# Rows of masked places made by ScalarE instead of VectorE, in a four-layer graph kernel

## The chip, the cores and the metric

The kernel runs on one core of a Trainium2 chip. The metric is the device time of one execution in microseconds (us). Three runs of the kernel before gave 1955.43, 1953.70 and 1954.86 us, median 1954.86.

## What is computed

Eight images (counted from 0), each with 1024 nodes of 128 features and a 1024x1024 adjacency of zeros and ones (int32), pass through four graph layers. Each layer works on `h = max(layernorm(x), 0)` and adds its result to `x`:

```
layer 1: for each node, the max over the features of its first 25 neighbours (lowest numbers),
         zero joins the max if it has 25 or fewer; out = relu([h, agg] @ W + b)
layer 2: graph attention, e = leaky_relu(src_i + dst_j, 0.2), masked by adj, softmax, times Wh
layer 3: h' = h W + b; e = q k^T / sqrt(128), leaky_relu, masked by adj, softmax, relu(a h')
layer 4: as layer 2, with 8 heads of 16 features
```

The adjacency is used as a mask in layers 2 to 4, and in layer 1 to find the first 25 neighbours.

## The kernel before

Each engine has a program of its own, in an order written out by hand, and they meet by semaphores. A row here is one tile of the adjacency: 128 nodes by 1024 places, so an image has eight rows, t = 0 to 7. `mask_row` (line 1063, VectorE) reads a row of `adj_sb` (int32) and writes `nmask`: 0 where there is an edge, -FAR (-2048) where there is none, in bfloat16. Three things read it:

- the search for neighbours in layer 1: `segment_tops` (line 1074) makes the row of the mask, then `score = nmask + pri` (line 1072, `pri` falls from 1024 with the place), then takes the eight largest of each of eight segments (MAX8, line 1085, eight instructions);
- TensorE's transposes into `mask_ps` (line 861), which ScalarE turns into `mask_t` of zeros and ones (line 610), for layers 2 and 4;
- the scores of layer 3: after q k^T (line 902) a product with a scaled identity adds -1e9 at masked places (line 903).

The loop `attention(b, ...)` on each engine holds layers 2 to 4 of image b, and parts of layer 1 for the next images are laid between them. Rows 4 to 7 of the search of image b+1 (`run_second`) stand on VectorE in the second layer of image b, behind `combine1(b, t)` for t = 0, 2, 4, 6. Rows 0 to 3 of image b+2 (`run_first`) stand in its third layer, behind `combine2` in the passes t = 2, 3, 5 and 6; in pass 3 two small `next_shift` (line 1051) stand ahead of it, which wait for ScalarE's `next_deviation` (lines 521 and 524), which ScalarE does in its pass t = 4. The last two images have no image b+2, and the last has no b+1. The buffers `nmask` and `idx` are double, by the parity of the image.

In the second layer TensorE makes for each t 48 products into `ps_a` (line 886), ScalarE copies them to `o1` (line 635), and `combine1` (lines 1333, 1336, 1338) scales them and adds them to x; the copy of t waits for `combine1` of t-2. In the third layer each pass runs: scores (TensorE), relu (ScalarE, line 661), leaky relu's sum and the row's max (VectorE, line 1348) and its negative (line 1352), exp (ScalarE, line 654), transposes (TensorE, line 921), copy (ScalarE, line 670), products with h' (TensorE, line 932), `combine2` (VectorE, lines 1358 to 1363). ScalarE's order in a pass t is exp of t-1, relu of t, copy of t-1.

SyncE loads the adjacency two rows at a time into `adj_sb`, which holds four rows; a load waits by `nmask_ready` until the rows that were there have been read (line 333). Before the loops a first part runs the search for images 0 and 1 and the gathers of image 0: POOL issues 13 indirect DMAs per row (line 428), and they begin when VectorE has the first four rows' indices.

Of the kernel before, what the change touches and what calls it, by code (L numbers as in the profile page):

```python
# [5 lines left out]
BF16 = mybir.dt.bfloat16  # L6
# [7 lines left out]
P = 128  # L14
# [25 lines left out]
def graph_layers_kernel(nc, x, adj, w0, b0, w1, w1_t, a1, ww_t, wb, wb_b, qw_t, qb, kw_t, kb, w3, a3, out):  # L40
# [19 lines left out]
    with ExitStack() as ctx:  # L60
# [26 lines left out]
        eps_sb = sb("eps_sb", [P, 1])  # L87
        pri = sb("pri", [P, N], F16)
# [46 lines left out]
        nmask = sb("nmask", [P, 2, T, N], BF16)  # L135
# [95 lines left out]
        nmask_ready = sem("nmask_ready")  # L231
# [76 lines left out]
        def _(sp):  # L308
# [19 lines left out]
            def load_adj_half(nb, f, first=False):  # L328

                for q in (2 * f, 2 * f + 1):  # L330
                    if not first:

                        sp.wait_ge(nmask_ready, nb * T + 2 * q - 2)
                        sp.sem_inc(requests_begun, 1)
                    load_adj(nb, q)
# [60 lines left out]
        def _(pool):  # L396
# [4 lines left out]
            pool.memset(eps_sb[:, :], EPS).then_inc(consts, 1)  # L401
            pool.memset(nothing[:, :], 0.0).then_inc(consts, 1)
# [6 lines left out]
            pool.wait_ge(consts, 10)  # L409
# [104 lines left out]
        def _(act):  # L514
# [91 lines left out]

            def turn_mask(b, j):

                act.wait_ge(mask_turned, b * T + j + 1)
                act.activation(mask_t[:, j, :], mask_ps[j % 2], ACT.Identity, bias=ones[:, 0:1], scale=1.0 / FAR)\  # L610
                    .then_inc(mask_t_ready, 1)

            def attention(b, has_next, has_far):
# [14 lines left out]
                if has_next:  # L628
                    next_turn_features(b + 1)
                for t in range(T):  # L630
                    act.wait_ge(out1_done, b * T + t + 1)
                    if t >= 2:

                        act.wait_ge(x2_ready, b * T + t - 1)
                    act.activation(o1[:, t % 2, :], ps_a[:, t % 2, 0:2 * (C + 1)], ACT.Copy)\  # L635
                        .then_inc(o1_ready, 1)
                    if t == 5:
                        layer_deviation(b, 1, 0)
                    if t == 6:
                        layer_norm(b, 1, 0)  # L640
# [10 lines left out]
                for t in range(T + 1):  # L651
# [14 lines left out]
                    if t:  # L666
                        act.wait_ge(probs_turned, b * T + t)
                        if t > 2:
                            act.wait_ge(out2_done, b * T + t - 2)
                        act.activation(p_t[(t - 1) % 2], wide_a, ACT.Copy).then_inc(probs_t_ready, 1)  # L670
                    if has_next and t == 6:
                        turn_chosen(b + 1)
# [39 lines left out]
            act.wait_ge(consts, 12)  # L712
            act.wait_ge(weights_in, N_WEIGHTS)
            for f in range(2):
                next_deviation(0, f)
                next_norm(0, f, True)
            next_turn_features(0)
            for f in range(2):
                next_deviation(1, f)
                next_norm(1, f, False)  # L720
            turn_chosen(0)
            for f in range(2):
                next_turn(0, f)
                layer_deviation(0, 0, f)
                layer_norm(0, 0, f)
# [4 lines left out]
            with act.Fori(0, B - 2) as b:  # L730
                attention(b, True, True)
            attention(B - 2, True, False)
            attention(B - 1, False, False)


        @block.tensor
        def _(pe):
# [117 lines left out]
            def turn_mask(b, parity, j):  # L855
                if j >= 2:
                    pe.wait_ge(mask_t_ready, b * T + j - 1)
                for t in range(T):
                    if j == 0:
                        pe.wait_ge(nmask_ready, b * T + t + 1)  # L860
                    last = pe.transpose(mask_ps[j % 2][:, rows(t)], nmask[:, parity, t, rows(j)], identb[:, :])
                last.then_inc(mask_turned, 1)

            def attention(b, parity, has_next, has_far):
# [31 lines left out]
                for t in range(T + 2):  # L896
                    if t < T:
                        if t >= 2:
                            pe.wait_ge(masked_ready, b * T + t - 1)
                        for f in range(2):  # L900
                            o, c = wide_e[t % 2][:, f * 512:f * 512 + 512], slice(f * 512, f * 512 + 512)
                            pe.matmul(o, q_t[:, rows(t)], k_t[:, c], start=True, stop=False)  # L902
                            last = pe.matmul(o, ident_big[:, :], nmask[:, parity, t, c], start=False, stop=True)  # L903
# [94 lines left out]
            pe.wait_ge(consts, 12)  # L998
# [38 lines left out]
        def _(dve):  # L1037
# [25 lines left out]
            def mask_row(nb, parity, t, own):  # L1063

                if t % 2 == 0:
                    dve.wait_ge(adj_loaded[t // 2], nb * 16 + 16)
                dve.tensor_scalar(nmask[:, parity, t, :], adj_sb[:, t % HALF, :], 0.0, -FAR, ALU.is_equal, ALU.mult)\
                    .then_inc(nmask_ready, 1)

            def score_of(parity, t):  # L1070

                return dve.tensor_tensor(score[:, :], nmask[:, parity, t, :], pri[:, :], ALU.add)  # L1072

            def segment_tops(nb, parity, own, t):

                mask_row(nb, parity, t, own)
# [3 lines left out]
                dve.wait_ge(nmask_ready, nb * T + t + 1)  # L1080
# [455 lines left out]
            dve.wait_ge(consts, 12)  # L1536
# [12 lines left out]
            dve.tensor_scalar(ident_big[:, :], ident[:, :], MASKED / FAR, None, ALU.mult).then_inc(sv, 1)  # L1549
# [94 lines left out]
```

## Time and profile before

| what | us |
|---|---|
| median of three runs | 1954.86 |
| the profiled execution | 1950.62 |
| its span | 1948.7 |
| TensorE matmul busy | 1364.6 |
| VectorE busy | 1423.3 |
| ScalarE busy | 1128.9 |
| GpSimd busy | 1000.2 |

The span runs from the first instruction to the last. No engine is busy for more than 73% of it: the engines take turns in waiting for one another, and what matters is which of them is waited for in each stretch. The mean granted TensorE clock was 0.877 of full speed.

### The profile page before, as it was taken

The page shows a single profiled execution, that of the slowest core. Times are in us where ns is not written, and L with a number is a line of the kernel's source. Part 1 is how long each engine was busy: PE and PEld are TensorE (multiplying, and loading weights), DVE is VectorE, ACT ScalarE, POOL GpSimd, SP SyncE. Part 2 cuts the span into 40 slices and gives each one's busy share as a digit, 9 for nine tenths or more (in the row PEclk, how much of TensorE's full clock was granted, in tenths as well). Part 3 has the DMA queues.
Part 4 walks back from the last instruction along what each step waited for, and adds up shares of the span by engine and source line. Part 5 has one row for each costly group of instructions (what it writes and reads, how often), then busy time and mean ns, then how long its engine had stood idle before and what let it go on. Part 6 is the DMA issues. An engine that isn't in the chain of part 4 may idle for free.

```text
span 1948.7 us, 35437 instructions
## 1 busy us (share of the span) xinstructions
PE 1364.6 (70%) x12963; PEld 1057.9 (54%) x12995; DVE 1423.3 (73%) x4142; ACT 1128.9 (58%) x1545; POOL 1000.2 (51%) x960
## 2 busy tenths in 40 slices
PE   0002677796769677796769678696769778787876
PEld 0001455575557566576557566576457566665654
DVE  6722587879678787889678787888778875884466
ACT  1100435884569635884569735784559735983686
POOL 2777747636675447636575447636575447300000
PEclk9999789897889788897889788897889889897988
DMA  4434225213251124203251124213251114100000
GB/s 160 118 83 53 47 84 84 65 20 97 53 104 37 42 83 87 62 22 82 66 105 38 42 82 70 77 24 80 67 105 39 28 42 53 26 12 2 1 1 12
DMA packets 73924, 114.65 MB, mean 59 GB/s; under 512 B 16724, under 2 KB 50647, under 8 KB 73687
## 3 DMA queue, kind: packets, MB, share of 16 engines
q0 software_dynamic: 29696, 60.88, 18.3%
q1 hardware_dynamic: 43990, 50.95, 7.9%
q8 instruction: 108, 1.77, 0.4%
q14 instruction: 130, 1.06, 0.2%
HBM read 103.37 MB, written 8.39 MB: 57 GB/s over the span
## 4 chain that ended last, share of the span: by engine, by line
PE 43%; DVE 24%; ACT 17%; issue 10%; POOL 4%; DMA 0%; SPq 0%; DVEq 0%; POOLq 0%; ACTq 0%; another core or an unknown queue 0%
PE ps_a L969 8%; PE ps_e L821 7%; ACT pos L604 6%; PE ps_m L932 5%; PE ps_m L957 4%; DVE best_in L1085 4%; POOL gathered L428 4%; PE ps_e L902 3%; ACT vp_sb L590 3%; PE ps_a L921 3%; DVE gathered L1188 2%; ACT h L531 2%; PE ps_a L886 2%; PE ps_a L832 2%; DVE score L1072 2%
## 5 line engine op out<-in xcount | busy, mean ns | idle before, releaser
L428 POOL DMA_INDIRECT gathered<-feature_table,idx x832 | 868.7, 1044 | 473.1 <-issue 247.3
L604 ACT ACTIVATE pos<-ps_e,big_dst 128x1024 bf16<-128x1024 f32 x552 | 564.9, 1196 | 18.1 <-DVE pos L1309 12.7
L1301 DVE TENSOR_TENSOR pos<-pos,mask_t 128x1024 bf16<-128x1024 bf16 x512 | 330.2, 688 | 23.3 <-ACT pos L604 22.6
L886 PE MATMUL ps_a<-vp_sb,pos 128*128 128x129 bf16 x3072 | 211.0, 234 | 63.5 <-DVE pos L1322 44.7
L422 POOL TENSOR_TENSOR all_out<-all_out,recip 128x1024 f32<-128x1024 f32 x8 | 15.4, 1929 | 436.1 <-DVE recip L1399 436.1
L886 PEld LDWEIGHTS ps_a<-vp_sb,pos 128*128 128x128 bf16 x3072 | 194.6, 104 | 81.5 <-DVE pos L1322 60.6
L969 PEld LDWEIGHTS ps_a<-vp_sb,pos 128*128 128x128 bf16 x4096 | 215.1, 104 | 30.9 <-DVE pos L1301 17.3
L969 PE MATMUL ps_a<-vp_sb,pos 128*128 128x102 bf16 x4096 | 230.3, 220 | 0.0
L1188 DVE TENSOR_TENSOR gathered<-gathered 128x128 f32<-128x128 f32 (+2 forms) x256 | 128.3, 522 | 59.5 <-DMA gathered<-feature_table,idx 55.1
L932 PE MATMUL ps_m<-pos 128*128 128x128 f32 x1024 | 140.2, 296 | 9.8 <-DVE xres L1363 9.8
L821 PE MATMUL ps_e<-h_t,src_bc 128*128 128x512 f32 x288 | 141.4, 614 | 0.0
L932 PEld LDWEIGHTS ps_m<-pos 128*128 128x128 f32 x1024 | 134.8, 212 | 11.1 <-issue 11.1
L902 PE MATMUL ps_e<-v_sb 128*128 128x512 f32 x256 | 132.1, 597 | 11.3 <-ACT v_sb L650 9.6
L1348 DVE CUSTOM_DVE_ANT_0 pos<-ps_e,pos 128x1024 f32<-128x1024 f32 x64 | 77.8, 1215 | 81.1 <-ACT pos L661 78.5
L957 PE MATMUL ps_m<-vp_sb,mask_t 128*128 128x136 bf16 x1536 | 116.2, 233 | 17.2 <-DVE vp_sb L1294 17.2
L957 PEld LDWEIGHTS ps_m<-vp_sb,mask_t 128*128 128x128 bf16 x1536 | 106.6, 100 | 23.8 <-DVE vp_sb L1294 23.8
L635 ACT ACTIVATE o<-ps_a 128x258 f32<-128x258 f32 x64 | 24.5, 384 | 157.1 <-PE ps_a L886 157.1
L428 POOL DMA_INDIRECT over_rows<-feature_table,over_idx x96 | 95.8, 998 | 34.5 <-issue 34.5
L921 PE MATMUL ps_a<-ident,pos 128*128 128x128 f32 x512 | 77.4, 300 | 50.5 <-ACT pos L654 50.4
L1085 DVE MAX8 best_in<-score 128x8 f16<-128x128 f16 x512 | 105.3, 278 | 2.2
L921 PEld LDWEIGHTS ps_a<-ident,pos 128*128 128x128 f32 x512 | 63.5, 153 | 75.3 <-ACT pos L654 69.2
L661 ACT ACTIVATE pos<-ps_e 128x1024 f32<-128x1024 f32 x64 | 65.2, 1018 | 64.7 <-PE ps_e L903 64.7
(174 smaller groups left out, 2234.0 us busy)
## 6 DMA issues: line engine op xcount, KB each, us to landing
adj_sb<-in_adj SPq DMA_DIRECT2D x32, 1024.0 KB, 5.7
gathered<-feature_table,idx POOLq DMA_INDIRECT x832
xin<-in_x SPq DMA_DIRECT2D x8, 512.0 KB, 5.2
x<-in_x SPq DMA_DIRECT2D x8, 512.0 KB, 4.0
feature_table<-h SPq DMA_DIRECT2D x8, 512.0 KB, 6.7
out_x<-xres SPq DMA_DIRECT2D x8, 512.0 KB
over_rows<-feature_table,over_idx POOLq DMA_INDIRECT x96, 4.9
w_sb<-in_w SPq DMA_DIRECT2D x1, 128.0 KB
```

What stands on the lines that cost most here:

```text
L428: pool.indirect_dma_start(out=out, out_offset=None, in_=tables[parity], in_offset=bass.IndirectOffsetOnAxis(ap=index, axis=0)).then_inc(do ...
L604: act.activation(pos[:, head % 2, j, :], wide_e[head % 2 if g else 1], ACT.Relu, bias=big_dst[:, j, head:head + 1], scale=STEEP).then_inc( ...
L821: last = pe.matmul(o[:, f * 512:f * 512 + 512], lhs, rhs[:, f * 512:f * 512 + 512], start=True, stop=True)
L886: last = pe.matmul(o, pos[:, part, j, rows(t)], vp[0][:, j, 0, k, part * W:part * W + W], start=(n == 0), stop=(n == 3 * T - 1))
L902: pe.matmul(o, q_t[:, rows(t)], k_t[:, c], start=True, stop=False)
L921: last = pe.transpose(tiles_a[:, j, :], e_sb[u % 2][:, rows(j)], ident[:, :])
L932: last = pe.matmul(ps_m[:, 0:C], p_t[u % 2][:, rows(j)], hp[:, j, :], start=(j == 0), stop=(j == T - 1))
L957: last = pe.matmul(ps_m[:, at:at + HEADS * W], mask_t[:, j, rows(t)], vp[1][:, j, :, k, W:2 * W], start=(n == 0), stop=(n == 3 * T - 1))
L969: last = pe.matmul(tiles_a[:, t, 0:6 * W], pos[:, head % 2, j, rows(t)], vp[1][:, j, head, :, :].rearrange("p k w -> p (k w)"), start=Fals ...
L1085: last = dve.max(best_in[:, t % HALF, 8 * g:8 * g + 8], score[:, width * g:width * g + width])
L1188: return dve.tensor_tensor(out, a, b, ALU.max)
L1301: dve.tensor_tensor(here, here, mask_t[:, j, :], ALU.min).then_inc(pos_ready, 1)
```

## The change

The row of masked places is made by ScalarE as `relu(-FAR * adj + FAR)`, so `far` is +FAR where there is no edge and 0 where there is one. `mask_row` and its instruction go from VectorE. Signs turn with it: the score is `pri - far`, the scale of `mask_t` is -1/FAR, and that of the scaled identity is negative. ScalarE gets `far_row` at: one row (HALF, which is 4) ahead of the copies of the second layer, rows 5, 6, 7 behind the copies of t = 0, 2, 4; and in the third layer rows 0 to 3 of image b+2 behind the copies `p_t` in passes 1, 2, 4 and 5, in pass 4 ahead of `next_deviation`. ScalarE's loop now holds two images, by parity, where it held one. A constant `far_sb` is set by POOL.

```diff
-        nmask = sb("nmask", [P, 2, T, N], BF16)
+        far = sb("far", [P, 2, T, N], BF16)
...
-                        sp.wait_ge(nmask_ready, nb * T + 2 * q - 2)
+                        sp.wait_ge(far_ready, nb * T + 2 * q - 2)
...
+            pool.memset(far_sb[:, :], FAR).then_inc(consts, 1)
...
+            def far_row(nb, parity, t):
+                if t % 2 == 0:
+                    act.wait_ge(adj_loaded[t // 2], nb * 16 + 16)
+                act.activation(far[:, parity, t, :], adj_sb[:, t % HALF, :], ACT.Relu, bias=far_sb[:, 0:1], scale=-FAR)\
+                    .then_inc(far_ready, 1)
...
-                act.activation(mask_t[:, j, :], mask_ps[j % 2], ACT.Identity, bias=ones[:, 0:1], scale=1.0 / FAR)\
+                act.activation(mask_t[:, j, :], mask_ps[j % 2], ACT.Identity, bias=ones[:, 0:1], scale=-1.0 / FAR)\
...
                 if has_next:
                     next_turn_features(b + 1)
+                    far_row(b + 1, 1 - parity, HALF)
...
+                    if has_next and t in (0, 2, 4):
+                        far_row(b + 1, 1 - parity, HALF + 1 + t // 2)
...
+                    if has_far and t in (1, 2, 4, 5):
+                        far_row(b + 2, parity, (1, 2, 4, 5).index(t))
...
             for f in range(2):
                 next_deviation(0, f)
                 next_norm(0, f, True)
+            for t in range(HALF):
+                far_row(0, 0, t)
             next_turn_features(0)
+            for t in range(HALF, T):
+                far_row(0, 0, t)
...
             turn_chosen(0)
+            for t in range(HALF):
+                far_row(1, 1, t)
...
-            with act.Fori(0, B - 2) as b:
-                attention(b, True, True)
-            attention(B - 2, True, False)
-            attention(B - 1, False, False)
+            with act.Fori(0, B - 3, 2) as even:
+                for parity in range(2):
+                    attention(even + parity, parity, True, True)
+            attention(B - 2, 0, True, False)
+            attention(B - 1, 1, False, False)
...
-                        pe.wait_ge(nmask_ready, b * T + t + 1)
-                    last = pe.transpose(mask_ps[j % 2][:, rows(t)], nmask[:, parity, t, rows(j)], identb[:, :])
+                        pe.wait_ge(far_ready, b * T + t + 1)
+                    last = pe.transpose(mask_ps[j % 2][:, rows(t)], far[:, parity, t, rows(j)], identb[:, :])
...
-            def mask_row(nb, parity, t, own):
-                if t % 2 == 0:
-                    dve.wait_ge(adj_loaded[t // 2], nb * 16 + 16)
-                dve.tensor_scalar(nmask[:, parity, t, :], adj_sb[:, t % HALF, :], 0.0, -FAR, ALU.is_equal, ALU.mult)\
-                    .then_inc(nmask_ready, 1)
...
-                return dve.tensor_tensor(score[:, :], nmask[:, parity, t, :], pri[:, :], ALU.add)
+                return dve.tensor_tensor(score[:, :], pri[:, :], far[:, parity, t, :], ALU.subtract)
...
-                mask_row(nb, parity, t, own)
                 if own.value:
                     dve.wait_ge(v_next, own.value)
-                dve.wait_ge(nmask_ready, nb * T + t + 1)
+                dve.wait_ge(far_ready, nb * T + t + 1)
```

## Rows read from the trace of the kernel before

**Rows 1.** Chain of waits from 886 us: start, us, what ran on it.
```profile
902.79 0.69 DVE nmask L1067
...
932.56 5.83 PE ps_e L821 x8
...
962.95 0.70 DVE nmask L1067
...
1037.41 1.78 PE ps_e L821 x4
```

**Rows 2.** Timeline, VectorE, second layer of image 3: start, duration, engine, line, operation, count, [idle before].
```profile
901.90 0.35 DVE L1333 SCALAR_TENSOR_TENSOR o_tot<-o,beta 128x129 f32<-128x129 f32 x1 [1.39 <-ACT o L635]
...
903.51 0.69 DVE L1072 TENSOR_TENSOR score<-nmask,pri 128x1024 f16<-128x1024 bf16 x1
...
905.80 0.33 DVE L1333 SCALAR_TENSOR_TENSOR o_tot<-o,beta 128x129 f32<-128x129 f32 x1
...
925.88 0.33 DVE L1333 SCALAR_TENSOR_TENSOR o_tot<-o,beta 128x129 f32<-128x129 f32 x1
```

**Rows 3.** Timeline, VectorE, second layer of the last image, 7.
```profile
1768.50 0.35 DVE L1333 SCALAR_TENSOR_TENSOR o_tot<-o,beta 128x129 f32<-128x129 f32 x1 [3.62 <-ACT o L635]
...
1788.42 0.35 DVE L1333 SCALAR_TENSOR_TENSOR o_tot<-o,beta 128x129 f32<-128x129 f32 x1 [1.78 <-ACT o L635]
```

**Rows 4.** Timeline, ScalarE, second layer of image 3.
```profile
890.09 5.13 ACT L604 ACTIVATE pos<-ps_e,big_dst 128x1024 bf16<-128x1024 f32 x5 [1.56 <-DVE pos L1309]
...
904.83 0.39 ACT L635 ACTIVATE o<-ps_a 128x258 f32<-128x258 f32 x1 [3.05 <-PE ps_a L886]
...
907.56 0.39 ACT L635 ACTIVATE o<-ps_a 128x258 f32<-128x258 f32 x1 [2.34 <-PE ps_a L886]
```

**Rows 5.** Groups of instructions by shape: count | busy us, mean ns | idle before.
```profile
L654 ACT ACTIVATE pos<-pos,neg_max 128x1024 f32<-128x1024 f32 x64 | 73.2, 1144 | 47.1 <-DVE neg_max L1352 47.1
...
L1067 DVE TENSOR_SCALAR nmask<-adj_sb 128x1024 bf16<-128x1024 int32 x64 | 44.3, 692 | 0.0
```

**Rows 6.** Timeline, ScalarE, third layer of image 3.
```profile
948.64 1.15 ACT L654 ACTIVATE pos<-pos,neg_max 128x1024 f32<-128x1024 f32 x1 [0.46 <-DVE neg_max L1352]
...
960.97 1.02 ACT L670 ACTIVATE pos<-ps_a 128x1024 f32<-128x1024 f32 x1
...
962.32 0.28 ACT L521 ACTIVATE n_rstd<-n_mv,eps_sb 128x4 f32<-128x4 f32 x1
...
967.39 1.15 ACT L654 ACTIVATE pos<-pos,neg_max 128x1024 f32<-128x1024 f32 x1 [4.56 <-DVE neg_max L1352]
```

**Rows 7.** Timeline, VectorE, third layer of image 3.
```profile
953.43 0.29 DVE L1363 SCALAR_TENSOR_TENSOR xres<-o,xres 128x128 f32<-128x128 f32 x1
...
962.87 0.16 DVE L1051 SCALAR_TENSOR_TENSOR n_shift<-n_mv,n_rstd 128x4 f32<-128x4 f32 x1 [0.22 <-ACT n_rstd L524]
...
962.95 0.69 DVE L1067 TENSOR_SCALAR nmask<-adj_sb 128x1024 bf16<-128x1024 int32 x1
...
965.95 1.20 DVE L1348 CUSTOM_DVE_ANT_0 pos<-ps_e,pos 128x1024 f32<-128x1024 f32 x1
...
996.04 0.29 DVE L1363 SCALAR_TENSOR_TENSOR xres<-o,xres 128x128 f32<-128x128 f32 x1
```

**Rows 8.** Timeline, VectorE, third layer of image 6.
```profile
1612.28 0.29 DVE L1363 SCALAR_TENSOR_TENSOR xres<-o,xres 128x128 f32<-128x128 f32 x1
...
1644.39 0.29 DVE L1363 SCALAR_TENSOR_TENSOR xres<-o,xres 128x128 f32<-128x128 f32 x1
```

**Rows 9.** Stretch of 2 us: busy and count of each engine, granted clock, DMA share, GB/s.
```profile
926.00:928.00 2.00, 0.00 (x0) 0.00 (x0) 1.86 (x11) 0.00 (x0) 0.00 (x0) 0.50 1.01 410
```

**Rows 10.** Timeline, ScalarE, before the first image.
```profile
16.52 1.65 ACT L531 ACTIVATE h<-xin,n_shift,n_rstd 128x128 f32<-128x128 f32 x4 [0.29 <-DVE n_shift L1051]
```

**Rows 11.** Timeline, VectorE, before the first image.
```profile
16.34 0.69 DVE L1067 TENSOR_SCALAR nmask<-adj_sb 128x1024 bf16<-128x1024 int32 x1
...
17.13 0.69 DVE L1072 TENSOR_TENSOR score<-nmask,pri 128x1024 f16<-128x1024 bf16 x1
```

More of the change, by code:

```diff
@@ L87, in graph_layers_kernel @@
         eps_sb = sb("eps_sb", [P, 1])
+        far_sb = sb("far_sb", [P, 1])
         pri = sb("pri", [P, N], F16)
@@ L229, in graph_layers_kernel @@
         v_next = sem("v_next")
-        nmask_ready = sem("nmask_ready")
+        far_ready = sem("far_ready")
         mask_turned = sem("mask_turned")
@@ L408, in _ @@
                       allow_small_or_imprecise_dtypes=True).then_inc(consts, 1)
-            pool.wait_ge(consts, 10)
+            pool.wait_ge(consts, 11)
             pool.affine_select(out=before[:, :], in_=ones_h[:, :], compare_op=ALU.is_gt, fill=0.0,
@@ L605, in ramps, with attention @@
                                    bias=big_dst[:, j, head:head + 1], scale=STEEP).then_inc(ramp_ready, 1)
+            def far_row(nb, parity, t):
[3 more added lines that the diff above has]
+                    .then_inc(far_ready, 1)
             def turn_mask(b, j):
                 act.wait_ge(mask_turned, b * T + j + 1)
-                act.activation(mask_t[:, j, :], mask_ps[j % 2], ACT.Identity, bias=ones[:, 0:1], scale=1.0 / FAR)\
+                act.activation(mask_t[:, j, :], mask_ps[j % 2], ACT.Identity, bias=ones[:, 0:1], scale=-1.0 / FAR)\
                     .then_inc(mask_t_ready, 1)
-            def attention(b, has_next, has_far):
+            def attention(b, parity, has_next, has_far):
                 nonlocal own
@@ L711, in _ @@
             own = Own()
-            act.wait_ge(consts, 12)
+            act.wait_ge(consts, 13)
             act.wait_ge(weights_in, N_WEIGHTS)
@@ L902, in attention @@
                             pe.matmul(o, q_t[:, rows(t)], k_t[:, c], start=True, stop=False)
-                            last = pe.matmul(o, ident_big[:, :], nmask[:, parity, t, c], start=False, stop=True)
+                            last = pe.matmul(o, ident_big[:, :], far[:, parity, t, c], start=False, stop=True)
                         last.then_inc(scores_done, 1)
@@ L996, in attention @@
                     project(b + 1, 0)
-            pe.wait_ge(consts, 12)
+            pe.wait_ge(consts, 13)
             pe.wait_ge(weights_in, N_WEIGHTS)
@@ L1535, in _ @@
             ch = None
-            dve.wait_ge(consts, 12)
+            dve.wait_ge(consts, 13)
             nxt0 = Own()
@@ L1548, in _ @@
             dve.tensor_copy(identb[:, :], ident[:, :]).then_inc(sv, 1)
-            dve.tensor_scalar(ident_big[:, :], ident[:, :], MASKED / FAR, None, ALU.mult).then_inc(sv, 1)
+            dve.tensor_scalar(ident_big[:, :], ident[:, :], -MASKED / FAR, None, ALU.mult).then_inc(sv, 1)
             for k in range(2):
```

## The prediction

> **What bounds the kernel now.** No engine is busy for three quarters of the span, so the page's busy shares decide nothing. I read the chain of waits first. It names the making of a mask row on VectorE (line 1067): once behind `combine1` in the second layer at 902.79, and once in the third at 962.95 [rows 1]. The same pattern stands in the other images. In the second layer all four mask rows of an image are in the chain; of the four in the third layer only that of pass 3 is.
>
> Then I read the timelines of that image. In the second layer VectorE's work from the first `combine1` (901.90) to the last (925.88) takes 23.98 us, and the rows show no idle time ahead of the later ones, where the first one waited 1.39 us for ScalarE's copy [rows 2]. The last image is a control: it has no search on VectorE, and the same eight `combine1` take 1788.42 - 1768.50 = 19.92 us, each waiting for a copy [rows 3]. So with the search VectorE is the bound, and without it TensorE's products are. The floor lies 4.06 us under today's stretch.
>
> In the third layer of image 3 the first to the last `combine2` take 996.04 - 953.43 = 42.61 us [rows 7], in image 6, which has no search of first rows, 32.11 us [rows 8]. There the engines hand each pass round, and no single one is the bound.
>
> **The change, part by part.**
>
> *Second layer, what VectorE loses.* The step from a mask row to its score is 903.51 - 902.79 = 0.72 us [rows 1, 2]. Four of them stand between the first and the last `combine1`: 4 x 0.72 = 2.88 us. 23.98 - 2.88 = 21.10 us, still above the floor of 19.92, so nearly all of it counts. The first step of image 3 can't give all: the copy of t = 1 starts at 904.83 and takes 0.39, so with some 0.1 us for the handover `combine1` can't start before 905.3, where 905.80 - 0.72 would be 905.08 [rows 2, 4]. That leaves about 2.6 us. Images with an earlier second copy give up to 2.88. I take 2.7 us. It holds for the seven images that have a next one: 7 x 2.7 = 18.9 us. What is late next is VectorE again, by its remaining 21 us.
>
> *Second layer, what ScalarE gains in work.* No row shows ScalarE reading int32 from SBUF. The nearest are exp from SBUF, 1144 ns mean [rows 5], and five consecutive ramps in 5.13 us, 1.03 us from start to start, also relu with a bias column [rows 4]. I take 1.14 us for one alone and 1.03 in a row. Bounds: 0.39 us, which the copy of a quarter of the elements takes [rows 4], and twice 1.03, if int32 were read at half the rate.
> Only a page has a price for such an instruction: the Trainium skill, ScalarE: Activation LUTs, section on what ACT_TABLE_LOAD costs, gives 280 ns plus 0.833 ns per element with a bias column, 1133 ns here, and says nothing of int32; the sum would be the same by it.
> Three rows lie behind copies. A copy and a row take 0.39 + 1.03 = 1.42 us, and the copies come 907.56 - 904.83 = 2.73 us apart with 2.34 idle [rows 4]. They hide in that idle time, and would up to 2.3 us each. The fourth row lies in the wait ahead of the first copy. Cost nothing. Uncovered, each would be 1.03 us on the copies, and TensorE waits for these two tiles later.
>
> *Third layer, passes 1 and 2.* ScalarE's row in pass 1 goes where it idled 0.46 us ahead of an exp [rows 6], so that exp is 1.03 - 0.46 = 0.57 us later, and TensorE's transposes and all that it has behind them (in order) about 0.4 to 0.57. In pass 2 another 1.03 us stands ahead of the next exp. Against it VectorE's search in pass 2 is 0.72 us shorter, so the row maximum of pass 3 comes about when it does now. Taken on: 0.4 us of delay in TensorE's order and so in the copy of pass 4.
>
> *Third layer, pass 4.* This is where it costs. ScalarE's new row stands between its copy (960.97) and `next_deviation` (962.32), and VectorE's `next_shift` (962.87) waits for that with all of its queue behind it: search, row maximum (965.95), and through this ScalarE's exp (967.39, idle 4.56 us before) [rows 6, 7]. So `next_shift` is 0.4 + 1.03 = 1.43 us later, the search behind it 0.72 shorter, the row maximum 0.7 us later. From there relu, scores, transposes and copies all come 0.7 later.
>
> *Third layer, passes 5 and 6.* ScalarE's row in pass 5 delays an exp by about 1 us; the transposes that need it stand behind the scores of the next pass on TensorE, which come later. VectorE's two shorter searches there are not in the chain. Nothing.
> Sum of the third layer: +0.7 us, in the six images that have one after next: +4.2 us. Bounds from the rows: -0.72 x 4 = -2.9 us per image if VectorE alone counted, 4 x 1.03 = +4.1 us if ScalarE alone did. The value is nearer to the middle since the chain names both engines here.
>
> *The waits that move.* ScalarE now waits for the loads of the adjacency, with copies and exps queued behind. Rows 4 to 7 of an image are loaded an image ahead. Rows 0 to 3 of the one after next are loaded once the rows before them are read, now at t = 0 and 4 of the second layer, earlier than before; from the last `combine1` to pass 1 it is 948.64 - 925.88 = 23 us [rows 2, 6]. Nobody waits. SyncE's queue keeps its order.
>
> *Signs, constant, ScalarE's loop of two images.* Same shapes and types for score, transposes, products: nothing. At the loop's end ScalarE waits for TensorE anyway.
>
> *First part.* The first score begins at 17.13 now, with a step of 17.13 - 16.34 = 0.79 us for its mask row [rows 11]. ScalarE ends its norms at 16.52 + 1.65 = 18.17 [rows 10] and the row at about 19.25: 2.1 us later. The next three rows save 3 x 0.79 = 2.4. The gathers begin 0.2 us earlier, and all behind them.
>
> *Sum.* -18.9 + 4.2 - 0.2 = -14.9 us. The profiled execution took 1950.62 us (span 1948.7), so 1935.7 for one like it; it lies 4.2 us under the median of the runs, 1954.86, from which the predicted time is 1940.0 us.
>
> **The rivals.**
>
> *A, slower: ScalarE is the bound of the third layer.* All four of its rows lie on the path, the exps being late by each, and VectorE's gain there is hidden: 6 x 4.1 = +24.7, and 24.7 - 18.9 - 0.2 = +5.6 us, 1960.5. It decides from 18.9 / 6 = 3.15 us per image. For it: the idle of only 0.46 us ahead of an exp, and the fixed order of its queue. Against: 4.56 us of idle ahead of the exp of pass 4 [rows 6], and that two rows of four meet transposes that are late anyway.
>
> *B, faster: the third layer gains too.* The one mask row in the chain goes and ScalarE's four are covered: 6 x -0.72 = -4.3; -23.4 in all, 1931.5. For it: that row in the chain [rows 1]. Against: what VectorE waits for ahead of it is ScalarE [rows 7].
>
> *C, the clock.* While TensorE waits for the end of the second layer its granted clock is 0.50, the lower of its levels [rows 9], and the eight products that follow take 5.83 us where four take 1.78 at the higher one [rows 1]. With 2.7 us less of waiting the clock might stay up: 5.83 - 3.56 = 2.3 us more in seven images, 1924. Against: at 926, where it is 0.50, TensorE would still be waiting.
> The Trainium skill, TensorE: Matmul & The Clock Gate, Part 1, says that the clock has two levels and follows how busy TensorE has been of late; by that a shorter wait can keep it up.
>
> *D, it does less than it says.* An int32 row costs twice as much, or copies come late behind the rows and half of the second layer's gain is lost. The first adds about 1 us to each third layer, 1946; the second gives 9.5 back, 1949.5.
>
> **How the numbers follow.** Forecast 0.62, A 0.08, B 0.14, C 0.04, D 0.12. The range of 1931 to 1952 takes in B and D and the forecast's own spread (third layer -0.7 to +2 us per image); outside are C and A. A change of 0.2% (3.9 us) can be told from none: faster 0.84 (forecast, B, C, half of D and a little more), same 0.08, slower 0.08.
>
> **What would show it.** Right: the stretch from first to last `combine1` is 21.1 to 21.4 us in images 0 to 6 and 19.9 in image 7; ScalarE's rows take 1.1 us; `next_shift` in the third layer waits over 1 us longer; that layer takes 43.3 us in images 0 to 5 and 32.1 in image 6. Wrong: a second layer still at 24 us, a third over 45.8 (A) or under 42 (B), or a granted clock of 1.0 at the end of the second layer (C).

## The result, and the profile after

The changed kernel takes 1928.4 us (median of 4 runs, 1927.9 to 1931.7), the kernel before 1955.1 in the runs beside it: a ratio of 0.986, interval 0.985 to 0.987, so 26.7 us less. The forecast was 1940.0, the range ended at 1931. The direction was right and the size was not: the gain is nearly twice the 14.9 us of the sum.

The profiled execution of after took 1928.75 us with a span of 1926.7, so the traces differ by 22.0 us. The busy times on the page of after:

```profile
PE 1354.8 (70%) x12963; PEld 1049.7 (54%) x12995; DVE 1382.4 (72%) x4078; ACT 1194.5 (62%) x1609; POOL 999.0 (52%) x961
```

VectorE lost 64 operations, ScalarE gained 64. TensorE's 12963 matmuls are those of before, and yet they took 1354.8 us for 1364.6.

VectorE in the second layer of image 3, after:

```profile
893.22 0.35 DVE L1347 SCALAR_TENSOR_TENSOR o_tot<-o,beta 128x129 f32<-128x129 f32 x1 [1.40 <-ACT o L645]
...
894.10 0.68 DVE L1087 TENSOR_TENSOR score<-pri,far 128x1024 f16<-128x1024 f16 x1
...
914.47 0.33 DVE L1347 SCALAR_TENSOR_TENSOR o_tot<-o,beta 128x129 f32<-128x129 f32 x1
```

First to last `combine1` is 914.47 - 893.22 = 21.25 us where it was 23.98 [rows 2]. In the seven images with a search it is 21.1 to 21.3. The control has not moved, 1766.13 - 1746.30 = 19.83 us against 19.92 [rows 3]:

```profile
1746.30 0.35 DVE L1347 SCALAR_TENSOR_TENSOR o_tot<-o,beta 128x129 f32<-128x129 f32 x1 [3.62 <-ACT o L645]
...
1766.13 0.35 DVE L1347 SCALAR_TENSOR_TENSOR o_tot<-o,beta 128x129 f32<-128x129 f32 x1 [1.78 <-ACT o L645]
```

ScalarE in the same layer. Its rows (L613) take 1.14 us and hide behind the copies (L645), which still find it idle:

```profile
892.71 0.39 ACT L645 ACTIVATE o<-ps_a 128x258 f32<-128x258 f32 x1 [4.18 <-PE ps_a L908]
892.99 1.14 ACT L613 ACTIVATE far<-adj_sb,far_sb 128x1024 bf16<-128x1024 int32 x1
896.11 0.39 ACT L645 ACTIVATE o<-ps_a 128x258 f32<-128x258 f32 x1 [1.98 <-PE ps_a L908]
```

The third layer, pass 4, ScalarE. Here the new row (950.55) stands ahead of `next_deviation`, as foreseen:

```profile
949.64 1.02 ACT L682 ACTIVATE pos<-ps_a 128x1024 f32<-128x1024 f32 x1
950.55 1.15 ACT L613 ACTIVATE far<-adj_sb,far_sb 128x1024 bf16<-128x1024 int32 x1
951.59 0.30 ACT L523 ACTIVATE n_rstd<-n_mv,eps_sb 128x4 f32<-128x4 f32 x1
...
956.39 1.15 ACT L666 ACTIVATE pos<-pos,neg_max 128x1024 f32<-128x1024 f32 x1 [3.85 <-DVE neg_max L1366]
```

and VectorE, which waits for it 4.70 us where it waited 3.60:

```profile
952.15 0.16 DVE L1073 SCALAR_TENSOR_TENSOR n_shift<-n_mv,n_rstd 128x4 f32<-128x4 f32 x1 [4.70 <-ACT n_rstd L526]
...
954.96 1.21 DVE L1362 CUSTOM_DVE_ANT_0 pos<-ps_e,pos 128x1024 f32<-128x1024 f32 x1
```

From the first relu of the layer to this exp it took 967.39 - 942.03 = 25.36 us before [rows 6] and takes 956.39 - 930.25 = 26.14 now: 0.8 us later, in six images. The chain of waits of after names both, the row on ScalarE and the score on VectorE, and ahead of them ScalarE's row of pass 1 and the eight q and k products (TensorE's products that make q and k for the third layer, 5.46 us for 5.83 [rows 1]):

```profile
921.15 5.46 PE ps_e L843 x8
...
936.29 0.59 ACT far L613
...
949.64 1.02 ACT pos L682
950.66 1.03 ACT far L613
952.67 0.70 DVE score L1087
```

So the terms that were worked out came about. What came on top shows when image 3 is cut in four: second layer (first to last `combine1`), from there to the first relu of the third layer, third layer to the last `combine2`, and from there to the first `combine1` of the next image. The columns are length, then for each engine its busy time and count, the granted clock, DMA share and GB/s. Before:

```profile
901.90:925.88 23.98, 20.36 (x336) 19.79 (x333) 22.94 (x80) 4.62 (x13) 12.98 (x13) 0.93 0.34 88
925.88:942.03 16.15, 9.32 (x19) 4.20 (x21) 12.95 (x85) 5.34 (x10) 3.74 (x4) 0.66 0.30 100
942.03:996.04 54.01, 44.89 (x276) 34.73 (x277) 37.12 (x120) 33.23 (x52) 40.99 (x41) 0.91 0.45 69
996.04:1123.90 127.86, 96.40 (x994) 74.17 (x994) 103.81 (x233) 97.59 (x118) 68.29 (x62) 0.84 0.22 53
```

After:

```profile
893.22:914.47 21.25, 19.86 (x335) 19.45 (x333) 20.28 (x77) 7.60 (x16) 12.96 (x13) 0.98 0.53 142
914.47:930.25 15.78, 8.96 (x19) 4.06 (x21) 12.95 (x85) 5.35 (x11) 3.38 (x4) 0.78 0.15 42
930.25:983.96 53.71, 43.79 (x276) 33.62 (x277) 34.64 (x116) 37.17 (x56) 39.68 (x40) 0.94 0.43 63
983.96:1111.68 127.72, 96.42 (x994) 74.16 (x995) 103.92 (x233) 98.84 (x120) 69.84 (x63) 0.84 0.23 56
```

The second stretch is 0.4 us shorter with no edit in it. The third should be 0.8 longer and is 0.3 shorter. In both the granted clock is higher, and TensorE does the same number of matmuls in less time. The fourth, at 0.84 in both, is the same to within 0.1 us. Image 3 is 222.00 - 218.46 = 3.5 us shorter, where the terms give -2.7 + 0.8 = -1.9. Images 1 to 6 are all 3.3 to 3.6 us shorter; image 0 is so by 0.5 only, and its third layer is 1.3 us longer.

The loads of the adjacency also lie elsewhere now (DMA share 0.30 before and 0.15 after in the second stretch). They are not what shortens it: VectorE and ScalarE are busy for as long in both (12.95, and 5.34 and 5.35 us), and only TensorE for less (9.32 and 8.96). Experiments 1 and 4 bear on this too.

Summed over the trace: second layers -19.5 (-19.4 in the seven, -0.1 in the control); third layers by the later exp +4.7 (6 x 0.79); the part before the first `combine1` -1.3; together -16.1. The rest, some -6, is in stretches without an edit: -1.0 from second layer to first relu, -4.9 in the third layers, -0.1 in the fourth layers and the end. The medians lie 4.7 us further apart than the traces; 4.5 of it is that the first trace of before is an execution that much below the median beside it.

### The profile page after: what moved, and what is told of

It is laid out like the page before. It is cut to its first block, busy times and chain, and to the rows that moved or that the text cites. A ratio compares the mean times of both kernels' runs of the same rounds, so it can differ in the third digit from the quotient of the medians.

```text
span 1926.7 us, 35420 instructions
## 1 busy us (share of the span) xinstructions
PE 1354.8 (70%) x12963; PEld 1049.7 (54%) x12995; DVE 1382.4 (72%) x4078; ACT 1194.5 (62%) x1609; POOL 999.0 (52%) x961
## 3 DMA queue, kind: packets, MB, share of 16 engines
q0 software_dynamic: 29696, 60.88, 18.9%
## 4 chain that ended last, share of the span: by engine, by line
PE 46%; DVE 20%; ACT 18%; issue 10%; POOL 4%; DMA 0%; SPq 0%; DVEq 0%; POOLq 0%; ACTq 0%; another core or an unknown queue 0%
PE ps_a L991 8%; PE ps_e L843 7%; ACT pos L606 6%; PE ps_m L954 5%; PE ps_m L979 4%; PE ps_e L924 4%; POOL gathered L430 4%; PE ps_a L908 3%; ACT vp_sb L592 3%; DVE best_in L1099 3%; PE ps_a L943 3%; ACT h L533 3%; DVE gathered L1202 2%; PE ps_a L854 2%; PE ps_a L828 1%
## 5 line engine op out<-in xcount | busy, mean ns | idle before, releaser
L645 ACT ACTIVATE o<-ps_a 128x258 f32<-128x258 f32 x64 | 24.6, 384 | 127.6 <-PE ps_a L908 125.2
```

## The experiments

Theory 1: the terms hold as worked out, some -15 us, and the rest is TensorE's clock, which spends less time at its lower level because of where its waits now fall. Theory 2: more was taken off the path than was counted, and the gain is as large with the clock kept up. Where an expectation sets another theory against the first, it says which.

**1. Both kernels with the clock kept up.** TensorE gets products that nobody reads (a "fill") in four of its long waits: ahead of the two halves of the turn behind the second layer (a turn is TensorE's transposes of the normed features for the next layer), ahead of the transposes of passes 4 and 7 of the third, and ahead of the second half of the turn behind the third. They are 74 in each of the images 0 to 5, and 50 in the last two, which have none in the third layer. Cut from the edit:

```
+ def fill(o, n):
+     for _ in range(n):
+         pe.matmul(o, identb[:, :], mask_t[:, 0, 0:o.shape[-1]], start=True, stop=True)
...
+ fill(ps_e[:, 0, :], (9, 23)[f])   # ahead of turn(b, 1, f)
...
+ if has_far and t in (5, 8):
+     pe.wait_ge(probs_t_ready, b * T + t - 1)
+     fill(ps_a[:, 0, :], 16 if t == 5 else 8)
...
+ fill(ps_e[:, 0, :], 18)           # ahead of turn(b, 2, 1)
```

The kernel before with it:

> The kernel before, with bf16 products that nobody reads laid into TensorE's four longest waits of each image (16 in pass 4 of the third layer's wait, 8 in its last wait, 32 around the turns at the end of the second layer, 18 at the end of the third), about 16 us of them, all shorter than the wait they fill. Theory 1 (the clock): the changed kernel gained more than its second layer because TensorE's lower clock level fell elsewhere; here the clock stays at 1.00 through these stretches, the eight products behind the second layer take 3.6 us where they took 5.8, the transposes and products of pass 4 about 3.0 where they took 5.4; some 4 us per image, 1925 us. Theory 2 (the schedule): the clock is not in the chain, the time stays within 5 us of 1955, or rises by what the products stick out of the waits.

The changed kernel with it:

> The changed kernel with the same products in the same places. Theory 1 (the clock): with the clock held up on both sides only the instruction counts are left, 2.7 us less in seven second layers and 0.7 more in six third layers: 15 us under the kernel before with the same products. Theory 2 (the schedule): ScalarE's rows shorten the third layer itself, and the distance is 22 to 27 us as without the products.

Measured: before 1906.3 us (ratio 0.976 [0.975, 0.977]), after 1886.6 (0.966 [0.965, 0.968]). The products alone bring 46.7 us to the kernel before, where theory 1 expected 30 (1925 us): the cause was right, its size missed by 19 us. The lower level costs that kernel more than all of this change brings. A product takes 3.62 / 16 = 0.23 us and ends before the exp that TensorE waits for; the q and k products, 5.8 us before [rows 1], take 3.7:

```profile
912.02 3.70 PE L821 MATMUL ps_e<-h_t,qk_w 128*128 128x512 f32 x8 [0.69 <-ACT h_t L569]
...
942.26 3.62 PE L858 MATMUL ps_a<-mask_t,identb 128*128 128x512 bf16 x16
946.31 1.09 PE L930 MATMUL ps_a<-ident,pos 128*128 128x128 f32 x8 [0.43 <-ACT pos L654]
```

The distance between the two kernels is 19.7 us, between the theories. Image 3, before with fill, then after with fill, the first three of the four stretches:

```profile
881.81:905.79 23.98, 23.04 (x351) 20.91 (x350) 22.94 (x81) 4.62 (x13) 12.98 (x13) 0.99 0.34 86
905.79:919.37 13.58, 10.45 (x37) 4.58 (x36) 11.35 (x81) 5.34 (x10) 1.77 (x2) 1.00 0.33 114
919.37:972.08 52.71, 47.70 (x305) 34.50 (x304) 38.34 (x126) 33.23 (x52) 40.22 (x42) 0.97 0.45 67
```

```profile
876.39:897.47 21.08, 21.08 (x343) 20.06 (x342) 20.18 (x77) 7.61 (x16) 12.81 (x13) 0.99 0.55 142
897.47:911.26 13.79, 11.90 (x47) 5.50 (x45) 11.56 (x81) 5.35 (x11) 1.89 (x2) 1.00 0.15 45
911.26:963.06 51.80, 46.15 (x305) 32.96 (x304) 35.74 (x121) 37.16 (x56) 38.99 (x40) 1.00 0.44 66
```

The second layer is 23.98 and 21.08 us with the clock up, as without: that term is the engines' own. With 1.00 in both, the second stretch is no longer shorter in after (13.79 against 13.58). That holds though the DMA shares there (0.33 and 0.15) still differ. The third layer to the exp of pass 4 is 25.4 to 25.7 us before and 26.3 to 26.6 after: the +0.8 too stays. And it stays to the end of the layer. Image 5 has the clock at 1.00 in all of its third layer in both kernels; before with fill, then after with fill:

```profile
1347.90:1398.80 50.90, 46.05 (x305) 32.94 (x304) 36.87 (x121) 33.22 (x52) 38.22 (x39) 1.00 0.44 63
```

```profile
1331.01:1382.83 51.82, 46.15 (x305) 32.97 (x304) 35.77 (x121) 37.17 (x56) 38.95 (x40) 1.00 0.44 62
```

With the clock up ScalarE's rows cost 0.9 us per third layer; without the fill the same layer is 0.3 us shorter in after than in before. But the clock wasn't up everywhere in before with fill: 0.97 in the third layer of image 3. Over all images the first three stretches hold 24 us at 0.50 there and 8 in after (length times the share at 0.50). 16 us at half speed cost at most 8, which could cover what is above 15; against it the fourth layers of after with fill took 5.2 us more in all. Theory 2's range is not reached, and theory 1 holds stretch by stretch better than in the total.

**2. The parts alone, and the kernel before again.** The rows of masked places for tiles 4 to 7 (second layer) on ScalarE, those for 0 to 3 made on VectorE as before; and the other way round, both in the loop over images only.

```
+ dve.tensor_scalar(far[:, parity, t, :], adj_sb[:, t % HALF, :], 0.0, FAR, ALU.is_equal, ALU.mult)
- far_row(b + 2, parity, (1, 2, 4, 5).index(t))      # second part alone
- far_row(b + 1, 1 - parity, HALF)                   # third part alone
- far_row(b + 1, 1 - parity, HALF + 1 + t // 2)      # third part alone
```

> The changed kernel, but in the loop over images the mask rows of the third layer (rows 0 to 3) are made by VectorE again, with positive sign; only rows 4 to 7, in the second layer, are ScalarE's. Theory 1 (the clock): second layer 21.2 us, that is -18.9 us, give or take what the clock adds or takes at the places where it falls; exps of the third layer start as in the kernel before, up to the exp of pass 4 25.4 us after the first relu. About 1936. Theory 2 (the schedule): the third layer's part of the gain (0.75 us in five images, and what the medians show beyond the trace, 8 us in all) is missing, and the time is 1936 to 1940 with a third layer of 42.6 us in every image.

> The changed kernel, but rows 4 to 7 in the second layer are made by VectorE again; only rows 0 to 3, in the third layer, are ScalarE's. Theory 1 (the clock): the exp of pass 4 starts 0.7 to 0.8 us later after the first relu than in the kernel before (26.1 us for 25.4); 4 us slower by that alone, and the clock may add or take a few us: 1950 to 1962. Theory 2 (the schedule): third layer of 41.9 us, 3 to 8 us faster than the kernel before, 1947 to 1952.

> The kernel before, unchanged, for a second trace of it. The first trace is of an execution of 1950.6 us, 4.5 us under the median. Theory 1 (the clock): the trace shows the same durations between events where TensorE's clock is high throughout, and other ones where it falls or rises (behind the second layer, pass 4, last pass of the third layer, fourth layer), which add up to the difference in time. Theory 2 (the schedule): every image is the same as in the first trace to 0.1 us, and the difference lies ahead of the first image or in the start.

Measured: the second layer's part alone 1929.8 us (0.988 [0.987, 0.990]), -23.2 against the runs beside it; the third's alone 1951.6 (0.999 [0.998, 1.000]), -1.4. The first has 25.36 us to the exp of pass 4, as before, the second 26.15, as after: the 0.8 us come with the rows in the third layer and with nothing else. And yet that part costs no time as a whole, and the other brings more than its 19 us: 1929.8 lies 6 us under what both theories gave it (1936, and 1936 to 1940), while 1951.6 lies in both ranges and does not tell them apart. Before again took 1953.7 (1.001 [1.000, 1.002]); in its second trace images 2 to 5 are those of the first, the part ahead of the first `combine1` is 1.8 us longer, image 0 0.9 longer and image 1 0.4 shorter. So the stages of before are a property of the kernel from image 2 on, and of the two expectations the second, that the difference lies in the start, came nearer.

**3. The parts alone, with the fill.**

> Mask rows of the third layer on VectorE, those of the second on ScalarE, with TensorE's waits filled as before. Theory 1 (the clock): the third layer's rows on ScalarE cost 0.79 us in six images, so this is 4.7 us faster than the changed kernel with the same products (1886.6), near 1882, though without the products it was 1.4 us slower than the changed kernel. Theory 2 (the schedule): it is 1 to 4 us slower, 1888 to 1891, as without the products.

> The kernel with ScalarE's rows in the third layer only, and with products that nobody reads in TensorE's four long waits. If only the counts and the clock act: second layer 23.97 us in seven images, the exp of pass 4 some 0.7 to 0.8 us later behind the first relu than in the kernel before with the same products, so +4.7 us in six images over it (1906.3), 1911, and whatever else differs lies in the fourth layer and the start of an image, where single images may be 1.5 to 7 us apart. If ScalarE's rows gain something not yet seen, the third layer is shorter than 39.5 us.

Measured: 1896.5 (0.971 [0.969, 0.972]) and 1926.8 us (0.986 [0.985, 0.988]). Both miss, the first by 6 to 14 us, the second by 16. The second part alone with fill should beat after with fill, and inside the second and third layers it does (25.5 us to the exp of pass 4, 0.85 less). It loses outside them: the seven stretches from the last `combine2` to the next `combine1` take 879.0 us in it and 865.5 in after with fill. The third part alone with fill loses there too, 875.4 us against the 860.3 of before with fill. One such stretch, a short one and a long one: image 2 of after with fill, then image 1 of the second part alone with fill:

```profile
754.75:876.39 121.64, 95.70 (x1011) 71.89 (x1009) 103.75 (x232) 98.72 (x120) 71.67 (x65) 0.88 0.26 60
```

```profile
537.88:666.47 128.59, 100.75 (x1012) 75.60 (x1010) 103.83 (x233) 98.95 (x120) 71.73 (x65) 0.84 0.24 56
```

Both have the same 18 products at its start and nothing else new in it, and it takes 121.6 us in one and 128.6 in the other, with the same instructions but for one or two at the edges and TensorE's taking 5.05 us more at a lower clock. Over seven images this stretch holds 253 us at 0.50 in the second part alone with fill, 243 in the third part alone with fill, 221 in after with fill, 218 in before with fill. That 32 and 25 us more at half speed can cost at most 16 and 12 us, of the 13.5 and 15.1 by which the stretches differ. Counting instructions did not forecast these two totals; why the clock falls more in their fourth layers stays open.

**4. A dose: score rows given back to VectorE.** One more score row per second layer is 0.69 us on an engine that bounds the stretch; no other engine gets an instruction more.

```
+ if has_next and t in (6,):       # (4, 6) for two rows
+     score_of(1 - parity, 4 + t // 2).then_inc(v_next, nxt.one())
```

> The changed kernel with one score row more on VectorE in the second layer of seven images (t = 6, computed twice). Theory 1 (the clock): the second layer is 0.72 us longer, 5 us by the count, but the clock's falls move too: the time changes by something other than 5 us, anywhere from 0 to 12. Theory 2 (the schedule): 5.0 us slower, 1933.4, with nothing else changed in the stretches between events.

> The changed kernel with two score rows more on VectorE in the second layer of seven images (t = 4 and 6). By the count 1.44 us per image, 10 us; one row more cost 16.2 us where the count says 5. Theory 1 (the clock places itself by when the waits begin, and an image's time moves in steps of some 3.4 us): the second row costs nearly nothing beyond the first, 1944 to 1950, with the exp of pass 4 26.15 us behind the first relu as in all kernels with ScalarE's rows there. Theory 2 (each row costs what it costs in some wait not yet seen): 1960, twice 16 us over the changed kernel.

Measured: 1944.6 us with one (0.996 [0.994, 0.997]), 1950.9 with two (0.998 [0.997, 0.999]). The first row costs 16.2 us where the count says 5.0, the second 6.2 (by the ratios, 18 and 5). The first result lies outside both theories' ranges, 0 to 12 and 5.0 us, the second 0.9 us above the first theory's. Image 3 with one row more:

```profile
901.28:923.41 22.13, 19.94 (x336) 19.53 (x333) 20.97 (x78) 7.61 (x16) 13.04 (x13) 0.98 0.50 136
923.41:940.52 17.11, 10.34 (x20) 4.50 (x21) 12.95 (x85) 5.34 (x11) 4.40 (x5) 0.70 0.15 43
940.52:995.40 54.88, 45.12 (x279) 34.79 (x277) 34.64 (x116) 37.02 (x56) 39.04 (x40) 0.91 0.44 67
```

The stretch with the edit grew by 0.88 us against after. The two behind it, with no edit, grew by 1.33 and 1.17, at a clock of 0.70 for 0.78 and of 0.91 for 0.94; the 0.91 is that of before. The DMA share of the second, 0.15, is that of after. Image 3 is back at 221.85 us, 0.15 under before, though four mask rows are still off VectorE. This is the clearest run: the part of the gain that wasn't forecast is lost again by less than 1 us of VectorE's work, which no count of work on the path gives. Image 3 with two more has a second layer of 22.87 us, and behind it stretches no worse than with one (16.66 and 54.68). Each image from its first `combine1` to that of the next, in us, the last one to the end:

| image | before | after | one row more | two rows more |
|---|---|---|---|---|
| ahead of 0 | 244.3 | 243.0 | 243.9 | 243.8 |
| 0 | 217.2 | 216.8 | 217.3 | 217.5 |
| 1 | 222.0 | 218.4 | 221.7 | 222.1 |
| 2 | 218.4 | 215.1 | 218.5 | 218.4 |
| 3 | 222.0 | 218.5 | 221.9 | 221.8 |
| 4 | 218.3 | 215.1 | 218.5 | 218.6 |
| 5 | 218.3 | 214.9 | 218.4 | 218.4 |
| 6 | 207.9 | 204.6 | 206.4 | 207.6 |
| 7 | 180.2 | 180.4 | 176.2 | 180.7 |

In images 1 to 5 an image takes about 215, 218.4 or 222 us and nothing between. One row more puts each of them back by 3.3 to 3.4 us, to where before had them; the second row hardly moves them (-0.1 to 0.4). That is the first theory of the second expectation. The 6.2 us of the second row lie elsewhere, 1.2 in image 6 and 4.6 in image 7, which has no row more in either kernel. So the change won in each of these images one whole step of 3.3 to 3.6 us, where its terms gave 1.9.

**5. `next_deviation` one pass earlier.** ScalarE computes it in pass 3 of the third layer, so that VectorE's `next_shift` of pass 3, with the row maximum of pass 4 behind it, finds it done.

```
- if has_far and t == 4:
+ if has_far and t == 3:
      for f in range(2):
          next_deviation(b + 2, f)
```

> The changed kernel with ScalarE's two small steps for the next norm (next_deviation) in pass 3 of the third layer instead of pass 4, so that VectorE's next_shift no longer waits 4.7 us for them with the search behind it. Both theories: the exp of pass 4 no longer waits 3.9 us; by the timeline the row maximum of pass 4 waits for its relu instead and comes some 4 us earlier, TensorE's wait of 4.2 us nearly goes and with it the half-speed products of pass 4 (1.5 us): 4 to 6 us in six images, 1892 to 1905.

> The kernel before with next_deviation in ScalarE's pass 3 of the third layer instead of pass 4. The changed kernel gained 35 us by that step. Here VectorE's search of pass 3 is 3.0 us instead of 2.3 and ScalarE has no rows: the stretch from first relu to the exp of pass 4 falls from 25.36 to some 21 to 21.5 us, in six images 24 us, and the slow products of pass 4 go as well: 1915 to 1925. If the change to ScalarE's rows is worth its count, 14 us, this stays 15 to 30 us over the changed kernel with the same step (1893).

Measured: after with it 1893.2 us (0.970 [0.969, 0.972]), before with it 1915.3 (0.980 [0.979, 0.981]). The wait for this value cost before 39 us, and after 31 (by the ratios) to 35 (by the medians). Both lie in their ranges. First relu to exp of pass 4 is 21.34 us in after and 21.32 in before, so at this exp the 0.8 us are gone: they came from the queue ahead of `next_deviation`. Behind it ScalarE's rows still cost: the exp of pass 5 comes 26.16 us behind the first relu for 25.83, and the six third layers take 288.5 us in after and 283.7 in before. ScalarE in after with it:

```profile
931.11 1.15 ACT L613 ACTIVATE far<-adj_sb,far_sb 128x1024 bf16<-128x1024 int32 x1
932.15 1.15 ACT L666 ACTIVATE pos<-pos,neg_max 128x1024 f32<-128x1024 f32 x1
```

This exp came after 3.85 us of idle time in after, and comes here straight behind a row.

**6. Fill and early deviation together.** All four fills, then the same with two more products ahead of seven of the eight source tiles of the second layer, then the first again without the fill of pass 4. The second edit, then the third:

```
+ if j == 1:
+     pe.wait_ge(mask_t_ready, b * T + T)
+ if j:
+     fill(ps_e[:, 0, :], 2)
```

```
- if has_far and t in (5, 8):
+ if has_far and t == 8:
```

> The changed kernel, next_deviation in pass 3, and products that nobody reads in TensorE's four long waits. The wait of pass 4 is short now (under 1 us), so its 16 products of 0.22 us stick out by some 2.5 us in six images (+15), the others give what they gave, about 4 us per image: between 1860 and 1880.

> As the kernel before in this list, with two products that nobody reads ahead of each source tile's first products in the second layer (where TensorE waits 0.7 to 1.3 us for each tile and its clock is at 0.50 until half of the first target tile is done). If the clock rises there 2 us or more before the eight tiles are complete, the second layer begins 1 to 2.5 us earlier in each image: 8 to 20 us; if the products at the low level take longer than the waits, it is slower by as much.

> The changed kernel with next_deviation in pass 3 and with the products in three waits, not in pass 4, where they stuck out by 3.4 us (6.28 us from the exp of pass 4 to its copy, for 2.87). By that 6 x 3.4 = 20 us under the 1894.9 of the one with four: 1875, the fastest so far; give or take 5 us for the clock in the fourth layer.

Measured: 1894.9 (0.971 [0.969, 0.974]), 1887.3 (0.965 [0.964, 0.967]) and 1878.1 us (0.962 [0.960, 0.965]). The first misses its range of 1860 to 1880: with the wait of pass 4 gone its fill had nothing to hide in, and from that exp to the copy behind it 6.3 us passed where 2.87 do without it. The second brings 7.7 us where 8 to 20 were expected. The third came as expected. It is the fastest of all and beats both kernels: 3.8% under before, and 46 (by the ratios) to 50 us under after. The same stretches of its image 3:

```profile
866.59:887.66 21.07, 21.02 (x344) 20.05 (x343) 20.16 (x76) 7.61 (x16) 12.80 (x13) 1.00 0.54 142
887.66:901.35 13.69, 11.75 (x45) 5.42 (x45) 11.45 (x81) 5.35 (x11) 1.88 (x2) 1.00 0.17 45
901.35:948.84 47.49, 42.27 (x285) 31.47 (x288) 36.03 (x121) 36.81 (x56) 35.91 (x39) 1.00 0.42 69
948.84:1077.59 128.75, 100.09 (x1011) 74.47 (x1009) 104.00 (x233) 98.77 (x120) 73.76 (x67) 0.86 0.27 58
```

## Why the prediction was right and wrong

*Second layer, VectorE:* right. 2.73 us in image 3 for 2.7, 19.4 in seven for 18.9, and what is late next is VectorE again: the copies still find ScalarE idle.

*ScalarE's rows:* right. 1.14 us alone; in the first part the four in a row take 4.25 us, 1.03 from start to start. int32 is read at the rate of fp32, and rival D has no case. They cost nothing behind the copies. Rival A, decided from 3.15 us per third layer, stayed at 0.8 to 0.9 (experiments 5 and 1).

*Third layer, pass 4:* the step was right in place and size. `next_shift` waits 1.1 us longer, and exp 4 is 0.79 us later for the 0.7 forecast.

*"From there relu, scores, transposes and copies all come 0.7 later":* this is the step that failed in the third layer, which was to take 43.3 us and takes 983.96 - 942.11 = 41.85 in image 3 (42.83 in image 0). Counted at one clock it is right: with the clock at 1.00 in both kernels the layer is 0.9 us longer (experiment 1). What failed is that TensorE's half-speed work was taken over unchanged. TensorE's transposes of pass 4 wait for that exp. Before, the row of them and the clock around it:

```profile
968.68 1.97 PE L921 MATMUL ps_a<-ident,pos 128*128 128x128 f32 x8 [3.86 <-ACT pos L654]
```

```profile
966.00:968.00 2.00, 0.00 (x0) 0.00 (x0) 1.90 (x7) 0.61 (x1) 1.39 (x3) 0.89 0.24 53
968.00:970.00 2.00, 1.32 (x6) 1.32 (x7) 1.93 (x6) 1.54 (x3) 1.70 (x2) 0.50 0.34 53
```

After:

```profile
957.69 1.09 PE L943 MATMUL ps_a<-ident,pos 128*128 128x128 f32 x8 [4.19 <-ACT pos L666]
```

```profile
957.00:959.00 2.00, 1.31 (x11) 1.31 (x12) 1.93 (x6) 1.74 (x4) 1.70 (x2) 0.95 0.42 53
959.00:961.00 2.00, 2.00 (x12) 2.00 (x11) 1.80 (x6) 1.97 (x3) 0.51 (x1) 0.50 0.28 43
```

The wait is 0.33 us longer in after, and the clock still falls later: only when the transposes are through, which therefore take 1.09 us for 1.97. Before, it had fallen while TensorE waited. From this exp to the copy 2.42 us pass for 3.30, which more than returns the 0.79. That the third layer's passes 5 and 6 move by "nothing" is a small miss of another kind: the steps from one `combine2` to the next there change by -0.7 and +0.7 us, which cancel, and they do so with the fill too.

*The clock:* the term that was missing, and the step that failed in the sum as a whole: it was put at nothing, with a reason given for one point alone. The sum left every half-speed stretch of TensorE at its length of before, and so took the 0.50 of the turn [rows 9] and its 5.83 us of products [rows 1] over. Rival C named the mechanism, but asked for it at one point alone, the end of the second layer, and got 0.04. The sign named for it, a clock of 1.0 at the end of the second layer, is there: right behind the last `combine1` of image 3 (914.47) the clock is 1.00, where it was 0.50 [rows 9], and so it is in images 1 to 6:

```profile
914.50:916.50 2.00, 0.00 (x0) 0.00 (x0) 1.86 (x11) 0.00 (x0) 0.00 (x0) 1.00 0.00 0
916.50:918.50 2.00, 0.00 (x0) 0.00 (x0) 1.25 (x10) 1.73 (x6) 0.00 (x0) 0.84 0.76 207
```

But it does not bring what C told. TensorE still waits, the clock falls before the q and k products begin at 921.15, and they take 5.46 us, not 3.56. What changed is where it falls and rises, in several places, each by a fraction: the q and k products (eight of them, 5.83 us before, 5.46 after) and the copies that wait for them, and pass 4. In after's stretches behind the edit the mean is 0.78 and 0.94 for 0.66 and 0.91.
The Trainium skill, TensorE: Matmul & The Clock Gate, Part 1, says that the chip watches TensorE's activity in windows that run on freely and do not start anew with a kernel. By that, the same wait is punished or not according to when it comes; the traces agree: the clock fell inside the wait of 3.86 us, and behind the end of the one of 4.19 us.

*First part:* -0.2 us was forecast, the trace has -1.3. The gathers there don't start earlier (37.34 us before, 37.49 after), so the reason given did not hold; 0.5 us go in the reductions on VectorE, the rest in TensorE's transposes and products. The second trace of before has this part 1.8 us longer than the first, so no cause is shown for 1.3.

*The rivals:* B's time, 1931.5, is near the result, and its sign came too, a third layer of 41.85 us, under 42. That is luck: its mechanism, ScalarE's rows covered, is excluded by the 0.79 us and by the 0.9 us with the clock up. What holds is the forecast's mechanism with a C that is spread over several places.

*The range:* its lower end was B. It held the spread of the third layer but nothing for the clock, which gave images 1 to 5 some 1.5 us each. (By the prediction's own list the chances for "faster" add up to 0.86, not 0.84; nothing hangs on it.)

Left open: which event decides when the clock falls in an image (it wasn't tried to shift one without changing the work); why an image's time moves by whole steps of 3.3 to 3.6 us; and why the fourth layer, alike in all kernels, takes 121.6 us in some images and 128.6 in others.

## What to carry to other kernels

Where TensorE has waits of several microseconds and works at the lower level after them, a shift of under 1 us elsewhere can move the time by several times its size (here 0.72 us of VectorE's work moved images 1 to 5 by 3.3 to 3.4 us each): put the half-speed stretches into the range, on both sides, before an edit is priced by counting. Then take that cost away first: fill the waits that are left with products nobody reads, as many as fit and none where the wait is gone, and look for the value that everyone waits for in the queue behind unrelated work (here `next_deviation`, over 30 us for moving one call).

## What the runs showed of the hardware that was not expected

- ScalarE's relu from int32 in SBUF to bf16, 128x1024, with a bias column: 1.14 us alone, 1.03 from start to start, the same as its exp on f32 [rows 5]. VectorE's `tensor_scalar` on the same input took 0.69 us.
- The mean granted clock of the whole execution says little about the time: with it at 0.886 the profiled execution of before with early deviation took 1910.5 us, with it at 0.919 that of the third part alone with fill took 1926.2; and two executions of the kernel with one row more, at 0.842 and 0.884, took 1945.4 and 1945.5.
- One 0.69 us row on VectorE in seven images cost 16.2 us, the next one 6.2, of which 4.6 in the last image, where no row was added.
- Products that nobody reads, 74 in an image, 0.23 us each at the higher level, gave the kernel before 46.7 us; in a wait that was gone, sixteen of them made each third layer over 3 us longer.
